# Windowed attention: a new order of jobs on TensorE, with the weighings of head pairs two and three side by side

**Profiler page.** How to read it: one execution, slowest core, us unless ns; L and a number is a source line. 1 busy time by engine, 2 the same in 40 slices (tenths; PEclk the granted TensorE clock), 3 DMA queues, 4 the chain that set the end, 5 groups by cost and what they waited for, 6 DMA issues and landing times. The chain is left out here.

```text
span 5193.4 us, 136697 instructions
## 1 busy us (share of the span) xinstructions
PE 4847.4 (93%) x38519; PEld 3622.6 (70%) x38519; DVE 3936.1 (76%) x9088; ACT 3769.2 (73%) x8417; POOL 3416.4 (66%) x6649
## 2 busy tenths in 40 slices
PE   4999999999999999999999999996999999999998
PEld 3677677777677777777777777674777777777776
DVE  4666667766667667676677666675899999999999
ACT  2777777777777777777777677775778788777887
POOL 5455555555555555564565555554899989989998
PEclk9999999999999999999999999998999999999999
DMA  2666676666676676666666666666112112112112
GB/s 75 159 167 160 155 171 157 162 168 153 160 168 160 163 169 162 161 159 161 163 158 163 164 157 157 167 161 177 50 67 68 67 67 72 67 67 69 66 67 68
DMA packets 343448, 681.83 MB, mean 131 GB/s; under 512 B 70188, under 2 KB 109352, under 8 KB 342632
## 3 DMA queue, kind: packets, MB, share of 16 engines
q1 hardware_dynamic: 334832, 670.38, 50.9%
q10 hardware_dynamic: 7800, 2.01, 0.2%
HBM read 174.66 MB, written 108.53 MB: 55 GB/s over the span
## 5 line engine op out<-in xcount | busy, mean ns | idle before, releaser
L684 DVE TENSOR_REDUCE neg_max<-ps_s 128x4 f32<-128x1024 f32 x975 | 1189.6, 1220 | 550.2 <-PE ps_s L385 542.8
L530 ACT ACTIVATE prob<-ps_t 128x1024 f32<-128x1024 f32 x972 | 995.1, 1024 | 491.3 <-PE ps_t L401 485.4
L422 PE MATMUL ps_o<-prob,v_sb 128*32 128x256 f32 x7776 | 1027.9, 385 | 15.9 <-ACT prob L530 15.8
L1291 ACT ACTIVATE scaled<-ps_y,gate 128x128 f32<-128x128 f32 x3072 | 887.0, 388 | 114.6 <-PE ps_y L1233 101.5
L1408 DVE SCALAR_TENSOR_TENSOR part<-ps_y,gate,part 128x128 f32<-128x128 f32 x2304 | 790.1, 343 | 35.7
L401 PE MATMUL ps_t<-st 97*128 97x256 f32 x3888 | 664.5, 293 | 42.7 <-DMA st<-max_rows 42.5
L385 PE MATMUL ps_s<-st 96*128 96x256 f32 x3900 | 663.8, 293 | 30.0 <-DVE neg_max L684 21.1
L422 PE MATMUL ps_r<-prob,ones 128*32 128x256 f32 x5184 | 685.3, 385 | 0.0
L401 PEld LDWEIGHTS ps_t<-st 97*128 97x128 f32 x3888 | 546.1, 190 | 177.5 <-DMA st<-max_rows 82.6
L666 DVE SCALAR_TENSOR_TENSOR nat<-ps_w,qk_bias,nat 128x512 fp32r<-128x512 f32 x492 | 366.6, 745 | 371.3 <-ACT nat L569 371.3
L1233 PE MATMUL ps_y<-e_hi,t_hi 128*128 128x512 f32 x1536 | 555.3, 443 | 90.0 <-DVE part L1408 61.6
(11 more groups left out here) (174 smaller groups left out, 11544.0 us busy)
## 6 DMA issues: line engine op xcount, KB each, us to landing
st<-nat SPq DMA_DIRECT2D x1312, 192.0 KB, 4.0
st<-nat SPq DMA_DIRECT2D x1312, 96.0 KB, 3.3
t_in<-mixed SPq DMA_DIRECT2D x105, 512.0 KB, 3.7
out_dram<-t_out SPq DMA_DIRECT2D x192, 256.0 KB, 2.2
y<-in_x_dram SPq DMA_DIRECT2D x152, 256.0 KB, 2.8
acc<-in_x_dram SPq DMA_DIRECT2D x148, 256.0 KB, 3.1
mixed<-acc SPq DMA_DIRECT2D x111, 256.0 KB, 2.6
mixed<-acc SPq DMA_DIRECT2D x185, 128.0 KB, 2.4
```

Source lines behind the costliest of these rows:

```text
L422: mm = pe.matmul(bank[first:first + HD, cols], left, prob[:, h, half * SEQ:(half + 1) * SEQ], start=(half == 0), stop=(half == 1), tile_po ...
L530: act.activation(prob[:, 2 * pair:2 * pair + 2, :].rearrange("p h s -> p (h s)"), ps_t[:], ACT.Exp, scale=SCALE).then_inc(exp_done, 1)
L684: dve.tensor_reduce(neg_max[:, k % 2, 4 * pair:4 * pair + 4], ps_s[:].rearrange("p (a t) -> p a t", a=4), AX.X, ALU.max, negate=True).then ...
L1291: last = act.activation(scaled[:, p, slot % 2, e - ON_DVE, :], ps_y[y][1][:, (e - ON_DVE) * D:(e - ON_DVE + 1) * D], ACT.Copy, scale=gate[ ...
```

**Starting point.**

| what | value |
|---|---|
| median of 3 runs | 5196.22 us |
| the profiled execution's own time | 5195.2 us |
| its span | 5193.4 us |
| TensorE (PE) busy | 4847.4 us, 93% |
| VectorE (DVE) busy | 3936.1 us, 76% |
| ScalarE (ACT) busy | 3769.2 us, 73% |
| GpSimd (POOL) busy | 3416.4 us, 66% |

**Computes.**

```python
# x: (4, 192, 128, 128); windows of 16 x 16 pixels at a step of 14: 9 x 9 x 4 = 324 windows
x = x + conv_ref(ln_c(x), Wq, Wk, Wv, gamma, beta)     # attention in windows
t = to_tokens(x)
x = from_tokens(t + ffn_ref(ln_t(t), ...))             # 8 experts, 2 taken

def conv_ref(x, Wq, Wk, Wv, gamma, beta):
    lx = windows of x, (324, 256, 192)
    lx = (lx - mu) * rsqrt(var + EPS) * gamma + beta
    q, k, v = lx @ Wq.T, lx @ Wk.T, lx @ Wv.T          # 6 heads of 32
    attn = softmax(q @ k.T * 192 ** -0.5)              # 256 x 256 for each head
    out = attn @ v
    return (out added into place) / (windows over each pixel)
```

**Modification.** The functions that do the work are the same; the order in which each engine calls them differs. On TensorE, both parts of the turn back go ahead of the first weighing. The first half of row turning and then projection part 1 go ahead of the second weighing, which the third follows directly. The second half of row turning stays last. The handing out of banks follows: turn0 now comes before qk1. ScalarE takes the turn back ahead of the first half of normalising, the first pixel copy ahead of projection part 1, and the second pixel copy ahead of the reciprocals. VectorE takes the lower halves of the projections ahead of the values, and the pixel statistics ahead of projection part 1. `groups_beside` and `pair_beside`, which say in which steps a job has work, are untouched.

```diff
@@ -61,13 +61,18 @@
 
 def jobs_beside(k):
 
-    out = [(f"qk{c}", pair_beside(k, c)) for c in (0, 2) if pair_beside(k, c) is not None]
+    out = []
+    if pair_beside(k, 0) is not None:
+        out.append(("qk0", pair_beside(k, 0)))
+    if pair_beside(k, 2) is not None:
+        out.append(("qk2", pair_beside(k, 2)))
     if k + 1 >= 0:
         out.append(("v", k + 1))
     out += [(f"back{part}", group) for group in groups_beside(k, BACK_AT) for part in range(2)]
+    out += [("turn0", group) for group in groups_beside(k, TURN_AT)]
     if pair_beside(k, 1) is not None:
         out.append(("qk1", pair_beside(k, 1)))
-    out += [(f"turn{half}", group) for group in groups_beside(k, TURN_AT) for half in range(2)]
+    out += [("turn1", group) for group in groups_beside(k, TURN_AT)]
     return out
 
 
@@ -474,33 +479,35 @@
                 def window(turn, k):
 
                     scores(turn, k + 1, 0)
-                    for c in (0, 2):
-                        if pair_beside(k, c) is not None:
-                            project(turn, pair_beside(k, c), c)
+                    if pair_beside(k, 0) is not None:
+                        project(turn, pair_beside(k, 0), 0)
+                    if pair_beside(k, 2) is not None:
+                        project(turn, pair_beside(k, 2), 2)
                     if k >= 0:
                         scores_t(turn, k, 0)
                     scores(turn, k + 1, 1)
                     if k + 1 >= 0:
-                        for half in range(2):
-                            project_v(turn, k + 1, half)
+                        project_v(turn, k + 1, 0)
+                    if k + 1 >= 0:
+                        project_v(turn, k + 1, 1)
                     if k >= 0:
                         scores_t(turn, k, 1)
                     scores(turn, k + 1, 2)
-                    if k >= 0:
-                        weigh(turn, k, 0)
                     for group in groups_beside(k, BACK_AT):
                         for part in range(2):
                             turn_back(turn, group, part)
                     if k >= 0:
+                        weigh(turn, k, 0)
+                    if k >= 0:
                         scores_t(turn, k, 2)
+                    for group in groups_beside(k, TURN_AT):
+                        turn_rows(turn, group, 0)
                     if k + 1 >= 0:
                         max_turn(turn, k + 1)
+                    if pair_beside(k, 1) is not None:
+                        project(turn, pair_beside(k, 1), 1)
                     if k >= 0:
                         weigh(turn, k, 1)
-                    if pair_beside(k, 1) is not None:
-                        project(turn, pair_beside(k, 1), 1)
-                    for group in groups_beside(k, TURN_AT):
-                        turn_rows(turn, group, 0)
                     if k >= 0:
                         weigh(turn, k, 2)
                     for group in groups_beside(k, TURN_AT):
@@ -595,31 +602,32 @@
 
                     if k >= 0:
                         exponentials(turn, k, 0)
-                    for c in (0, 2):
-                        if pair_beside(k, c) is not None:
-                            qk_upper(turn, pair_beside(k, c), c)
+                    if pair_beside(k, 0) is not None:
+                        qk_upper(turn, pair_beside(k, 0), 0)
+                    if pair_beside(k, 2) is not None:
+                        qk_upper(turn, pair_beside(k, 2), 2)
                     if k >= 0:
                         exponentials(turn, k, 1)
-                    for group in groups_beside(k, NORM_AT):
-                        normalise(turn, group, 0)
                     for group in groups_beside(k, BACK_AT):
                         for part in range(2):
                             z_upper(turn, group, part)
+                    for group in groups_beside(k, NORM_AT):
+                        normalise(turn, group, 0)
                     if k >= 0:
                         exponentials(turn, k, 2)
                     if k + 1 >= 0:
                         copy_max(turn, k + 1)
                         max_row(turn, k + 1)
+                    for group in groups_beside(k, TURN_AT):
+                        copy_pixels(turn, group, 0)
                     if pair_beside(k, 1) is not None:
                         qk_upper(turn, pair_beside(k, 1), 1)
                     if k >= 0:
                         logarithms(turn, k)
                     for group in groups_beside(k, TURN_AT):
-                        copy_pixels(turn, group, 0)
+                        copy_pixels(turn, group, 1)
                     if k >= 0:
                         reciprocals(turn, k)
-                    for group in groups_beside(k, TURN_AT):
-                        copy_pixels(turn, group, 1)
                     for group in groups_beside(k, NORM_AT):
                         normalise(turn, group, 1)
 
@@ -697,21 +705,22 @@
                     if k >= 1:
                         output(turn, k - 1)
                     maxima(turn, k + 1, 1)
+                    if pair_beside(k, 2) is not None:
+                        qk_lower(turn, pair_beside(k, 2), 2)
+                    if pair_beside(k, 0) is not None:
+                        qk_lower(turn, pair_beside(k, 0), 0)
                     if k + 1 >= 0:
                         values(turn, k + 1)
-                    for c in (0, 2):
-                        if pair_beside(k, c) is not None:
-                            qk_lower(turn, pair_beside(k, c), c)
                     maxima(turn, k + 1, 2)
                     for group in groups_beside(k, BACK_AT):
                         for part in range(2):
                             z_lower(turn, group, part)
                     for group in groups_beside(k, STATS_AT):
                         row_statistics(turn, group)
+                    for group in groups_beside(k, PIX_AT):
+                        pixel_statistics(turn, group)
                     if pair_beside(k, 1) is not None:
                         qk_lower(turn, pair_beside(k, 1), 1)
-                    for group in groups_beside(k, PIX_AT):
-                        pixel_statistics(turn, group)
 
                 for k in range(FIRST, 0):
                     window(0, k)
```

**Outcome.** Faster: a run takes 2.2% less time than it did.

| | median | runs | ratio to the kernel before |
|---|---|---|---|
| before | 5194.73 us | 4 | 1 |
| after | 5078.45 us (5074.55 to 5083.76) | 4 | 0.978 (0.9767 to 0.9793) |

The change makes the kernel 116 us faster.

A forecast was written before the change was run, and what follows sets the result against it. The attention part, about 3700 of 5193 us, was taken as bound by TensorE's own order and issue density. Gains of 40, 14 and 26 us sum to 80, of which 74 were kept: 5122 us, range 5090 to 5175.

The forecast's parts named there:

- denser issue: On TensorE, second and third weighings touch: 162 x 0.25 = 40 us in even windows, 72 x 0.19 = 14 us in odd.
- a wait for a bank that goes: Second half of row turning no longer waits for VectorE to free projection 1's bank: 26 us over the attention part.
- leaving a weighing: On TensorE, going from a weighing to another kind of work costs about 0.21 us.
- entering one: On TensorE, going into a weighing costs a little more, put at 0.04 us.
- Moving the turn back only swaps neighbours: On TensorE, the turn back going ahead of the first weighing was given no gain or loss.
- the third weighing's wait for its exponential gets no worse: On TensorE, this wait stays as it was, since the same work still lies between; no us counted.
- What gives back: A few denser windows may join TensorE's wait for the row of maxima; 74 of the 80 us are kept.
- The feared delay of the first exponential through late reciprocals: On ScalarE, 0.7 us in 144 row-turning windows: 100 us lost against 80 won, 5216 us; slower by over 0.2%: 0.06.

**Why the forecast was wrong: right direction, terms missing and one too small.**

The forecast was 5122 us, from 54 us of denser issue on TensorE and 26 us of a wait for a bank that goes. Measured were 5078.45 us. Three steps failed: the term for denser issue was too small (54 us, measured 74 us), moving the turn back was put at nothing (undone alone it costs 98 us), and VectorE's new order stood nowhere in the sum (its pixel statistics undone alone cost 29 us).

**The main cause** is the order of the jobs around the second and the third weighing. TensorE's stretch from the turn of the maxima to the end of the step, with row turning and projection 1, went from 1096.7 to 979.8 us over the 324 steps, 117 us, and the kernel as a whole won 116 us. By the block lengths of the two traces, 74 us of this stretch are denser issue, 29 us a wait of the second half of row turning for its bank, and 16 us a wait of the third weighing for its exponential; new small waits take 2 us back. Outside the stretch, gains and losses of 52 and 57 us nearly cancel.

Moves undone alone in the changed kernel confirm the parts. Projection 1 put between the weighings again cost 55 us (5128.53 us), the banks handed out to projection 1 ahead of row turning again 26 us (5101.45 us), and VectorE's pixel statistics at their old place, whose wait lies outside that stretch, 29 us (5105.73 us). These differences are of ratios to the kernel before, good to about 11 us each. They are no shares of the 116 us: two more moves undone alone, told below, cost 98 and 42 us, and the five together come to 250 us. No run undid alone the place of row turning in odd steps (22 us of the 74), VectorE's lower halves ahead of the values, or ScalarE's earlier pixel copies; what these are worth is argued from the traces.

**Denser issue: mechanism right, term too small.** I put leaving a weighing at 0.21 us, read from the trace, and entering one at 0.04 us, for which I had no row. Entering was the larger part: a weighing starts 0.20 us behind the short transpose of the maxima, where the projection now starts 0.03 us behind it, 0.17 us saved. Leaving gave 0.11 us (the block of the second weighing went from 1.00 to 0.89 us) and 0.02 us in the projection, whose slow first step, which I had charged to leaving, stayed at 0.32 us behind the transpose. The third weighing itself gave 0.02 us. An even step thus got shorter by 0.33 us without row turning and 0.31 us with it, an odd one with row turning 0.30 us, by the median blocks, small new waits left out. That is 90 x 0.33 + 72 x 0.31 + 72 x 0.30 = 74 us, where I had 162 x 0.25 + 72 x 0.19 = 54 us. The run with projection 1 between the weighings gave 55 us for the even steps (50 us by its trace), where I had 40 us. The Trainium skill, in "TensorEngine Tiling (Array Packing)", Key Properties, says that changing the tiling mode drains TensorE. The trace agrees that a change costs time: the weighings are the only multiplies of the form 128*32, the distance between multiplies grows at their borders, and the seam between two weighings takes 0.21 us like any step within. A full drain it does not show: the first multiply behind a weighing starts 0.31 us after the last of the weighing, which is listed with 0.39 us, though ends are modelled.

**The wait for the bank: right, in size and cause.** Forecast 26 us. With the banks handed out as before, and the weighings still side by side, the kernel was 26 us slower, 20 us of it in the third weighing's block. The distance of two weighings was not enough by itself, since ScalarE reaches the projection's copy only behind an exponential and the issue of a DMA.

**"Moving the turn back only swaps neighbours": wrong.** This step put the move at nothing, as it took only TensorE's own order into account. On TensorE the move costs 0.20 us in each of 144 steps, 29 us, as the first weighing starts 0.20 us behind the last transpose. But it starts the copies of the turn back one weighing (1.00 us) earlier, and the jobs that the change pulled forward need those banks. With the turn back alone put behind the first weighing again, the kernel took 5173.34 us, 98 us more, and lost nearly all of the gain: row turning waited 0.84 us in 72 steps, projection 1 0.76 us in 36. The same move alone in the kernel before made it 58 us slower, as VectorE there frees the projection's bank only behind the values. So the same move loses alone and wins in company. What company it needs is read from the traces: row turning and projection 1 pulled forward, which wait without it, and VectorE's new order, without which it waits itself. Normalising put back ahead of the turn back's copies on ScalarE costs 42 us (5116.19 us), 33 us of it through the same bank.

**VectorE's new order: left out of the sum.** In the kernel before, the pixel statistics stood behind the lower half of projection 1, and VectorE idled 2.32 us for that one with the statistics at hand. They then took 1.13 us, the first maxima of the next step started 0.80 us behind their scores, and TensorE's second scores waited for these. The list of waits showed it (15.4 us for `neg_max` in the stretch), and the diff moved the statistics. I read neither against the other. Undone alone it cost 29 us. The Trainium skill, in "TensorE: Matmul & The Clock Gate", Architectural detail, calls the queues of ScalarE and VectorE strict FIFO. The trace agrees: the statistics, whose input had been copied a step earlier, started at 1928.06 us, behind the instruction that had waited until 1927.39 us.

**Two smaller waits that also went.** I had said that the third weighing's wait for its exponential gets no worse; it went, 16 us in 36 odd steps. The late turn back was its cause: it went when the turn back alone was moved in the kernel before, and came back when the turn back alone was put behind the first weighing in the changed kernel. The scores 0 gained 17 us. With the turn back alone moved in the kernel before they gained 14 us, but with it put back in the changed kernel they lost nothing (184.7 us against 185.3 us), so another part of the change also removes this wait. Which one is open.

**What gives back: right in kind.** I kept 6 us for it. The wait for the row of maxima grew by 15 us, from 42.5 to 57.5 us over the span. The feared delay of the first exponential through late reciprocals did not come: the wait for it would stand in the block of the values, ahead of the transposed scores 1, and that block took 394.6 us after and 392.6 us before.

**What to carry to other kernels.**

When jobs share a few buffers in a fixed order, price a reordering from who frees the buffer, on every engine's queue. A move that looks neutral or costly on the bottleneck engine can be what makes another move pay, so try moves together and take each out of the whole before judging it.

Put ready work ahead of an instruction that waits, in each in-order queue; read the list of small waits of the bottleneck engine against every line of the diff. And keep multiplies of one tile shape together: count both borders of each group, 0.1 us and more a side here.

**What the runs showed of the hardware.**

What entering a weighing (form 128*32) costs depends on what stands before it: 0.09 us behind a 512-column multiply (0.32 us instead of 0.23 us) and 0.17 us behind a 128-column transpose, where full-width work, the third transposed scores or projection 1, starts 0.03 us behind one. The projection's own first step is slow behind either: 0.34 us behind a weighing and 0.32 us behind a transpose; behind the scores a projection's first step mostly takes 0.23 to 0.24 us, but in the kernel before it took 0.30 us or more in 74 of the 162 even steps, and the cause of that is open.

That ScalarE issues a DMA in 0.74 us and runs no activation meanwhile (idle for 0.89 us ahead of the next one, which had its input ready) was not in my count either.
